# Building the token map of a mixture-of-experts layer on chip, and turning round the router product

### Which function is being tuned?

```python
xn = _layernorm(x, axis=-1)
x = x + attention(xn, W, gamma, beta, eta, lam_logit) + ffn(xn, router_weight, w1, w2)

def ffn(x, router_weight, w1, w2):
    logits = x @ router_weight                       # [4096, 8]
    probs = softmax(logits)
    _, topk_idx = top_k(probs, 2)
    routing_map = one_hot(topk_idx, E).sum(axis=1)
    local_probs = probs * routing_map
    y1, y2 = split(einsum('th,ehf->tef', x, w1), 2, axis=-1)
    g = silu(y1) * y2
    o = einsum('tef,efh->teh', g, w2)
    return einsum('teh,te->th', o, local_probs)
```

### Which lines change?

Two parts. The logits are formed for four tiles at once, with the 128x8 router block stationary and 512 tokens moving (8 products), copied to SBUF and turned back by four small transposes; `xnt` grows to two buffers of 4096 columns over the key tiles. The map no longer goes through DRAM: for each of the 64 columns of positions VectorE builds a one-hot row of the position's low 7 bits and one of its tile number, the latter multiplied by the payload, and TensorE sums 64 products of the two into PSUM, already in the layout that the gathers want. The loads of the key tiles now stand behind the last logits product; `wt_sb` has a semaphore of its own.

```diff
-            e.dma_start(out=wt_sb[...], in_=d_wt[...]).then_inc(const_ld, 16)
+            e.dma_start(out=wt_sb[...], in_=d_wt[...]).then_inc(wt_ld, 16)
...
-        k_load(0)
-        k_load(1)
-        e.wait_ge(map_dma, MAP_ALL)
-        e.wait_ge(map_v, 1)
-        e.dma_start(out=mapb[0:NT, :], in_=d_map[:, :].rearrange("(j r) o -> j (r o)", r=128)).then_inc(
-            map_ld, 16)
-        for c in range(2, NCH):
+        e.wait_ge(lgt_mm, NTIL // 4)
+        for c in range(NCH):
             k_load(c)
...
-        def logits(t):
-            for bk in range(2):
-                e.wait_ge(ntp_ev, 2 * t + bk + 1)
-                for jj in range(4):
-                    dc = 4 * bk + jj
-                    m = mm(pb[7][:, 8 * t:8 * t + 8], par(xnt, t)[:, 128 * dc:128 * dc + 128],
-                           rwt[:, 8 * dc:8 * dc + 8], start=(t == 0 and dc == 0), stop=(dc == 7),
-                           skip_group_check=True)
+        def logits(g):
+            if g >= 2:
+                e.wait_ge(lgt_ev, g - 1)
+            e.wait_ge(ntp_ev, 8 * (g + 1))
+            for dc in range(8):
+                m = mm(pb[6 + g % 2][0:8, 0:512], rwt[:, 8 * dc:8 * dc + 8],
+                       xnt[g % 2][:, 512 * dc:512 * dc + 512], start=(dc == 0), stop=(dc == 7),
+                       skip_group_check=True)
+            m.then_inc(lgt_mm, 1)
+
+        def logits_back(g):
+            e.wait_ge(lgt_ev, g + 1)
+            for q in range(4):
+                t = 4 * g + q
+                m = mm(pb[4][:, 8 * t:8 * t + 8],
+                       lgT[0:8, 512 * (g % 2) + 128 * q:512 * (g % 2) + 128 * q + 128], ident[0:8, 0:8],
+                       is_transpose=True, start=(t == 0), stop=(t == NTIL - 1), skip_group_check=True)
             m.then_inc(log_mm, 1)
...
-        e.wait_ge(map_v, 3)
-        mm(pb[6][:, 0:128], tokm[:, :], ident[:, :], is_transpose=True, ...)
-        mm(pb[6][:, 128:256], pm[:, :], ident[:, :], is_transpose=True, ...).then_inc(map_t, 1)
-        e.wait_ge(rt_v, 57)
-        e.wait_ge(map_v, 8)
+        for n in range(NOH):
+            e.wait_ge(oh_ok, 3 * (n + 1))
+            for k in range(OH):
+                m = mm(pb[6][:, 0:2 * NT], oh_lo[n % 2][:, 128 * k:128 * k + 128],
+                       oh_v[n % 2][:, 2 * NT * k:2 * NT * k + 2 * NT],
+                       start=(n == 0 and k == 0), stop=(n == NOH - 1 and k == OH - 1),
+                       skip_group_check=True)
+            m.then_inc(map_t, 1)
+        e.wait_ge(rt_v, RTV)
+        e.wait_ge(map_v, 5)
...
+        for n in range(NOH):
+            if n >= 2:
+                e.wait_ge(map_t, n - 1)
+            k0 = OH * n
+            e.tensor_tensor(oh_hi[n % 2][:, :].rearrange("p (k j) -> p k j", j=NT),
+                            jt[:, :].unsqueeze(1).to_broadcast([128, OH, NT]),
+                            phi[:, k0:k0 + OH].unsqueeze(2).to_broadcast([128, OH, NT]),
+                            OP.is_equal).then_inc(oh_ok, 1)
+            e.tensor_tensor(oh_lo[n % 2][:, :].rearrange("p (k r) -> p k r", r=128),
+                            row[:, :].unsqueeze(1).to_broadcast([128, OH, 128]),
+                            plo[:, k0:k0 + OH].unsqueeze(2).to_broadcast([128, OH, 128]),
+                            OP.is_equal).then_inc(oh_ok, 1)
+            e.wait_ge(oh_ok, 3 * n + 1)
+            e.tensor_tensor(oh_v[n % 2]..., oh_hi[n % 2]..., pay[:, 2 * k0:2 * k0 + 2 * OH]...,
+                            OP.mult).then_inc(oh_ok, 1)
...
+        def logits_out(g):
+            e.wait_ge(lgt_mm, g + 1)
+            if g >= 2:
+                e.wait_ge(log_mm, g - 1)
+            e.activation(lgT[0:8, 512 * (g % 2):512 * (g % 2) + 512], pb[6 + g % 2][0:8, 0:512],
+                         AF.Identity, bias=zcol[0:8, :], scale=onecol[0:8, :]).then_inc(lgt_ev, 1)
...
-        for k in range(2 * NTIL):
-            e.indirect_dma_start(d_map[0:NT * 128, 0:2], GIOA(posi[:, k:k + 1], 0),
-                                 pay[:, 2 * k:2 * k + 2], None).then_inc(map_dma, 16)
...
-        e.wait_ge(rt_v, 59)
-        e.wait_ge(par_v, 9)
-        e.wait_ge(log_mm, NTIL)
+        e.wait_ge(rt_v, RTV)
+        e.wait_ge(map_t, NOH)
+        e.wait_ge(log_mm, NTIL // 4)
```

More of the change, by code:

```diff
@@ L26 @@
 NYV = 10
+OH = 8
+NOH = 2 * NTIL // OH
 GIOA = IndirectOffsetOnAxis
@@ L59, in build_nc @@
     d_jt = nc.dram_tensor("jt", [128, NT], F32, kind="ExternalInput").ap()
+    d_row = nc.dram_tensor("row", [128, 128], F32, kind="ExternalInput").ap()
     d_pay = nc.dram_tensor("pay", [128, 4 * NTIL], F32, kind="ExternalInput").ap()
     d_xnscr = nc.dram_tensor("xnscr", [L, D], F32, kind="Internal").ap()
-    d_map = nc.dram_tensor("map", [NT * 128, 2], F32, kind="Internal").ap()
     d_y = nc.dram_tensor("y", [L + 128, D], F32, kind="ExternalOutput").ap()
@@ L79, in build_nc @@
     dmask = sal("dmask", [128, 128])
+    mask = sal("mask", [128, 128])
+    tms = sal("tms", [128, 128])
     iotac = sal("iotac", [128, 4])
@@ L88, in build_nc @@
     pay = sal("pay", [128, 4 * NTIL])
-    posi = sal("posi", [128, 2 * NTIL], dt=I32)
     widx = [sal(f"widx{k}", [128, NT], dt=I32) for k in range(4)]
@@ L104, in build_nc @@
     wt_sb = sal("wt_sb", [128, 8192])
+    KT_AT = alloc_ptr[0]
     kt = [sal(f"kt{i}", [128, 1024]) for i in range(2)]
+    XA_AT = alloc_ptr[0]
     xaT = sal("xaT", [128, 1024])
@@ L111, in build_nc @@
     gus = sal("gus", [128, 2048])
+    S_AT = alloc_ptr[0]
     s_sb = sal("s_sb", [128, 512])
@@ L134, in build_nc @@
     xnr = sal("xnr", [128, 4096])
-    xnt = sal("xnt", [128, 2048])
-    mask = sal("mask", [128, 128])
-    tms = sal("tms", [128, 128])
     ones = sal("ones", [128, 128])
@@ L141, in build_nc @@
     thr = sal("thr", [128, 32])
+    row = sal("row", [128, 128])
+    lgT = sal("lgT", [8, 1024])
     jt = sal("jt", [128, NT])
@@ L163, in build_nc @@
     posf = sal("posf", [128, 64])
+    posi = sal("posi", [128, 64], dt=I32)
+    plo = sal("plo", [128, 64])
+    phi = sal("phi", [128, 64])
     nt8 = sal("nt8", [128, 8])
@@ L172, in build_nc @@
     wbase = sal("wbase", [128, NT])
-    mapz = sal("mapz", [128, 2 * NT])
     P0_END = alloc_ptr[0]
[L177 to L180, removed]
+    xnt = [sal("xnt0", [128, 4096], at=KT_AT), sal("xnt1", [128, 4096])]
+    assert alloc_ptr[0] <= S_AT
+    oh_lo = [sal("oh_lo0", [128, OH * 128], at=XA_AT), sal("oh_lo1", [128, OH * 128])]
+    oh_hi = [sal("oh_hi0", [128, OH * NT]), sal("oh_hi1", [128, OH * NT])]
+    oh_v = [sal("oh_v0", [128, OH * 2 * NT]), sal("oh_v1", [128, OH * 2 * NT])]
+    assert alloc_ptr[0] <= S_AT
+    tok1 = sal("tok1", [128, NT], at=YB_AT)
     isz = sal("isz", [128, NT])
-    assert alloc_ptr[0] <= YB_AT + 4096
     assert max(P0_END, END) <= 229300, (P0_END, END)
@@ L188, in S @@
         return es.enter_context(nc.semaphore(name))
-    c0_ld, const_ld, par_v, par_s, y_init = S("c0_ld"), S("const_ld"), S("par_v"), S("par_s"), S("y_init")
+    c0_ld, const_ld, wt_ld, par_v, par_s, y_init = S("c0_ld"), S("const_ld"), S("wt_ld"), S("par_v"), S("par_s"), S("y_init")
     xr_ld = [S(f"xr_ld{i}") for i in range(4)]
@@ L195, in build_nc @@
     st_v, sd_s, rsd_v, xn_v = S("st_v"), S("sd_s"), S("rsd_v"), S("xn_v")
-    ntp_mm, ntp_ev, log_mm = S("ntp_mm"), S("ntp_ev"), S("log_mm")
+    ntp_mm, ntp_ev = S("ntp_mm"), S("ntp_ev")
+    lgt_mm, lgt_ev, log_mm = S("lgt_mm"), S("lgt_ev"), S("log_mm")
     rt_v, rt_s, rt_t = S("rt_v"), S("rt_s"), S("rt_t")
-    map_zv, map_z, map_dma, map_ld, map_v, map_t = (S("map_zv"), S("map_z"), S("map_dma"), S("map_ld"),
-                                                    S("map_v"), S("map_t"))
+    oh_ok, map_t, map_v = S("oh_ok"), S("map_t"), S("map_v")
     kt_ld = [S("kt_ld0"), S("kt_ld1")]
@@ L251, in piece @@
         return q % RING, 16 * (q // RING + 1)
+    RTV = 62
     def n_x(t, h):
@@ L263, in n_g @@
         return 2 + 5 * t + (1, 2, 4)[c]
-    MAP_ALL = 16 * 2 * NTIL
     NC0 = 16 * 4
-    LDC = 16 * (8 + 12)
+    LDC = 16 * 13
+    LDW = 16 * 8
     def sync_program(e):
@@ L281, in sync_program @@
                          (revi8, d_revi), (etain, d_eta), (lmlin, d_lml), (gbg, d_gam), (gbb, d_bet),
-                         (thr, d_thr), (jt, d_jt), (pay, d_pay)):
+                         (thr, d_thr), (jt, d_jt), (row, d_row), (pay, d_pay)):
             e.dma_start(out=dst[:, :], in_=src[:, :]).then_inc(const_ld, 16)
@@ L287, in sync_program @@
             e.dma_start(out=wt_sb[:, 1024 * i:1024 * i + 1024],
-                        in_=d_wt[128 * i:128 * i + 128, :]).then_inc(const_ld, 16)
+                        in_=d_wt[128 * i:128 * i + 128, :]).then_inc(wt_ld, 16)
         for i in range(8):
@@ L339, in tensor_program @@
                 m.then_inc(ntp_mm, 1)
-            if t >= 1:
-                logits(t - 1)
-        logits(NTIL - 1)
+            if t >= 4 and t % 4 == 1:
+                logits(t // 4 - 1)
+            if t >= 4 and t % 4 == 3:
+                logits_back(t // 4 - 1)
```

(95 more changed lines are left out.)

### What did one profiled run look like?

How to read it: one execution, slowest core, us unless ns; L and a number is a source line. 1 busy time by engine, 2 the same in 40 slices (tenths; PEclk the granted TensorE clock), 3 DMA queues, 4 the chain that set the end, 5 groups by cost and what they waited for, 6 DMA issues and landing times.

```text
span 6040.4 us, 59055 instructions; the slowest of 8 cores (6029.0 to 6040.4 us)
## 1 busy us (share of the span) xinstructions
PE 5817.7 (96%) x22559; PEld 3363.6 (56%) x22559; DVE 1126.0 (19%) x1646; ACT 713.4 (12%) x964; POOL 1528.0 (25%) x1554
## 2 busy tenths in 40 slices
PE   9159999999999999999999999999999999999999
PEld 8125555555555555555555555555555555555544
DVE  4101112211112111111221111111111222111100
ACT  3001111101111111111111111111111111011100
POOL 1412222222222222222222222222222222222332
PEclk9999999999999999999999999999999999999999
DMA  7997667667767667767766777676776776667997
GB/s 227 151 166 235 229 225 248 226 225 234 233 225 232 230 230 231 236 229 230 241 227 228 230 227 234 228 235 226 236 236 223 238 236 228 228 231 227 292 312 247
DMA packets 229206, 1397.02 MB, mean 231 GB/s; under 512 B 28513, under 2 KB 29224, under 8 KB 110520
## 3 DMA queue, kind: packets, MB, share of 16 engines
q0 software_dynamic: 215776, 1336.65, 68.6%
q1 hardware_dynamic: 13160, 56.60, 4.4%
HBM read 1322.23 MB, written 88.22 MB: 234 GB/s over the span
## 4 chain that ended last, share of the span: by engine, by line
PE 96%; another core or an unknown queue 2%; DMA 1%; DVE 0%; issue 0%; SPq 0%; ACT 0%; POOL 0%; DVEq 0%; POOLq 0%; ACTq 0%
PE pb L402 45%; PE pb L419 23%; PE pb L495 11%; PE pb L446 7%; PE pb L468 2%; PE pb L459 2%; PE pb L378 2%; PE pb L324 1%; PE pb L366 1%; PE pb L479 1%; PE pb L336 1%; DMA xnscr<-xnr 1%; PE pb L437 0%; DMA mapb<-map 0%; DMA xr<-x 0%
## 5 line engine op out<-in xcount | busy, mean ns | idle before, releaser
L402 PE MATMUL pb<-ring,xT 128*128 128x512 f32 (+1 forms) x6816 | 2758.7, 558 | 0.2 <-ACT xT L834 0.2
L402 PEld LDWEIGHTS pb<-ring,xT 128*128 128x128 f32 x6816 | 1271.8, 190 | 1276.9 <-issue 1007.8
L419 PE MATMUL pb<-ring,gT 128*128 128x512 f32 x3124 | 1412.7, 605 | 0.0
L939 POOL DMA_INDIRECT ring<-w1ab,widx x568 | 534.7, 941 | 1944.9 <-PE pb L419 1572.3
L419 PEld LDWEIGHTS pb<-ring,gT 128*128 128x128 f32 x3124 | 590.0, 194 | 671.0 <-issue 667.1
L939 POOL DMA_INDIRECT ring<-w2ab,widx x355 | 335.9, 946 | 1403.4 <-PE pb L402 1361.1
L495 PEld LDWEIGHTS pb<-w_t,gus 128*128 128x128 f32 x5120 | 594.4, 192 | 54.4 <-issue 45.9
L495 PE MATMUL pb<-w_t,gus 128*128 128x64 f32 x5120 | 589.0, 273 | 0.0
L686 DVE TENSOR_TENSOR g_t<-sil,pb 128x512 f32<-128x512 f32 (+1 forms) x213 | 137.1, 644 | 2126.9 <-PE pb L402 2115.4
L939 POOL DMA_INDIRECT ring<-w1c,widx x284 | 297.6, 1048 | 690.8 <-PE pb L402 621.5
L446 PE MATMUL pb<-wt_sb,xaT 128*128 128x512 f32 x1024 | 444.7, 592 | 0.0
(11 more groups left out here) (137 smaller groups left out, 2486.7 us busy)
## 6 DMA issues: line engine op xcount, KB each, us to landing
xr<-x SPq DMA_DIRECT2D x32, 512.0 KB, 5.2
xnscr<-xnr POOLq DMA_DIRECT2D x32, 512.0 KB, 6.0
kt<-xnscr SPq DMA_DIRECT2D x32, 512.0 KB, 6.5
y<-yb POOLq DMA_DIRECT2D x32, 512.0 KB, 8.7
ring<-w1ab,widx POOLq DMA_INDIRECT x568, 6.7
ring<-w2ab,widx POOLq DMA_INDIRECT x355, 6.4
ring<-w1c,widx POOLq DMA_INDIRECT x284, 7.6
wt_sb<-wt SPq DMA_DIRECT2D x8, 512.0 KB, 13.9
```

Source lines behind the costliest of these rows:

```text
L402: m = mm(bnk[:, 0:width], xT[t % 2][:, 128 * dc:128 * dc + 128], ring[r][:, width * jj:width * jj + width], start=(dc == 0), stop=(dc == 7 ...
L419: m = mm(pb[2 + hh][:, 0:512], gT[:, 128 * fj:128 * fj + 128], ring[r][:, w0:w0 + 512], start=(fj == 0), stop=(fj == NFJ - 1), skip_group_ ...
L939: e.indirect_dma_start(ring[q % RING][:, 0:cols], None, d_wtab[tab][0:TABROWS[tab], :], GIOA(widx[tab][:, t:t + 1], 0), element_offset=off ...
```

### What were the times without the change?

| | before |
|---|---|
| time, 3 runs | median 6059.78 us (lowest 6054.68) |
| profiled execution, time | 6042.22 us |
| its span on the slowest core | 6040.4 us |
| TensorE busy, whole span | 5817.7 us (96%) |
| first stage, 60 to 100 us: PE, DVE, ACT busy of 40 us | 40.00, 19.04, 14.57 us |
| the same stretch: share of the DMA engines, GB/s | 0.66, 210 |
| 220 to 240 us: PE busy of 20 us; DMA share, GB/s | 0.00; 0.92, 105 |
| load of a tile of x: issue to landing | 5.2 us |
| store of a tile to xnscr: issue to landing | 6.0 us |

### Faster or slower?

Change in run time: -1.3%.

| | before | after |
|---|---|---|
| undisturbed executions | 6054.68, 6059.78 us | 5971.75, 5977.50, 5978.10 us |
| ratio of them | | 0.9866, 95% interval 0.9837 to 0.9894 |
| median of four executions | 6174.74 us | 6020.66 us |
| profiled execution: time, spans by core | 6042.22; 6029.0 to 6040.4 us | 5978.10; 5941.0 to 5976.2 us |
| first product of the main loop, mean of 8 cores (least, most) | 367.3 us (360.1, 374.4) | 277.9 us (274.6, 280.1) |

The medians hold executions in which one die ran at a lower clock, which befalls both kernels, so the ratio is the figure to use: the change makes the kernel 1.3% faster, about 80 us.

The account below looks back on a forecast made before the run. TensorE was taken to bound the whole kernel, with only the start shrinking: the loop starts about 88 us earlier, an unfilled ring gives back a few, so 6058 us becomes 5975 us, range 5935 to 6010.

Parts of the forecast that it names:

- Only the start can shrink; the loop stays: Whole kernel: the change leaves the TensorE-bound main loop alone, so only the time before its first product, at 374 us, shrinks.
- Logits at 1.1 us a tile, 3.5 us a tile in all, done near 135 us: First stage: eight products of about 0.56 us per four tiles; 3.5 us a tile replaces 5.0, ending logits 40 to 45 us earlier.
- The one-hot rounds take 27 us, and the map is ready near 195 us: Behind the logits: eight rounds of three VectorE operations, 3.3 us each, replace scatters (88.5 us to landing) and reload (11.45 us).
- The copy, not the map, sets the new start: Before the main loop: the copy of x into y is queued ahead of the first key tiles and decides when they land.
- The copy is issued 35 us earlier but is lengthened by the gathers; key tiles at 275 to 290 us: DMA before the loop: copy issued some 35 us earlier, weight gathers share its engines; key tiles and weights at 275 to 290 us.
- The loop starts 88 us earlier: Main loop start: it starts in earnest about 88 us earlier, taking the kernel from 6058 us to 5975 us, 1.4% less.
- a ring not filled ahead: Main loop: a ring not filled ahead at the earlier start gives back a few of the 88 us.

### Why the sum of the prediction nearly held and several of its steps did not

The forecast was 5975 us in a range of 5935 to 6010 us. The undisturbed executions took 5971.75, 5977.50 and 5978.10 us, a ratio of 0.9866 (0.9837 to 0.9894) to those of before. The median of four executions, 6020.66 us, lies above the range: time lost to a lower granted clock had no term in the sum (see behind the steps). That the sum hit the undisturbed times is luck: errors of about 20 to 30 us in its steps cancelled.

The main cause, which the runs show: the map of rows is made on chip, in 28 us (184.6 to 212.8 us), where before 64 scatters of small packets stood in line with a 17.3 MB copy of x into y, took 88.5 us each to land (12.2 us with the copy left out), and a reload of 11.45 us followed. With that part of the change alone the main loop starts 72 us earlier (295.4 in place of 367.3 us) and the kernel takes 5992.45 us beside 6053.01 and 6060.08; with the logits alone the loop starts 8 us earlier and the kernel takes 6038.69 us. Both together: 89 us. The loop then lasts the same 5666 us as before on the cores at full clock.

Step by step:

1. **Only the start can shrink; the loop stays.** Right on the cores at full clock: 6040.4 - 374.45 and 5945.8 - 279.85 are both 5666 us.
2. **Logits at 1.1 us a tile, 3.5 us a tile in all, done near 135 us.** Wrong, the term was mis-sized. The trace counts such an fp32 product as two instructions (before: 512 for 256 products of the logits), and I took eight at 0.56 us where there are 16 at 0.49: 7.81 us for four tiles, 1.95 us a tile and not 1.1. Besides, TensorE idles while VectorE and ScalarE prepare the next tiles (21.5 us of waits for the normalized tile between 20 and 160 us), so a tile takes 4.3 us, and the logits end at 161.8 us, 14 us earlier than before (175.9 us) in place of 40 to 45.
3. **The one-hot rounds take 27 us, and the map is ready near 195 us.** The first half is right: eight rounds of 745, 1219 and 1335 ns, 28 us from end to end. (Worked out by elements, 0.75 us for 568 gives 3.6 us a round and not the 3.3 that the forecast put down; the measured sum is 3.3.) They began later because of step 2: the map was ready at 212.8 us, 51 us behind the logits, where the forecast left 60.
4. **The copy, not the map, sets the new start.** Right, and shown: with the copy left out of the changed kernel the first product stands at 237.0 us in place of 277.9, and the row gather lands 15 us after its issue in place of 56. What landed last was this gather (277.9 us) and not the key tiles (268.3 us).
5. **The copy is issued 35 us earlier but is lengthened by the gathers; key tiles at 275 to 290 us.** Both halves were wrong and cancelled. It was issued 17 us earlier (130.8 in place of 147.5 us). And it was not lengthened but shortened: from its issue to the key tiles behind it 168 us passed before (147.5 to 315.8) and 138 us after (130.8 to 268.3). The missing term is that the scatters also slowed the copy, as the copy slowed them. The last piece of the copy took 155.4 us to land before, 168.5 with the new logits but still the scatters, and 124.6 with the map made on chip and the old logits, beside gathers.
6. **The loop starts 88 us earlier, and a ring not filled ahead gives back a few.** It starts 89.4 us earlier in the mean of the cores; nothing was given back, as the loop at full clock lasts as long as before.

What the sum did not have at all, a term that it put at nothing: in the profiled execution of after, four of the eight cores (2, 3, 4 and 5) ran nearly all of the first 160 us of the loop at a granted clock of 0.81, the others at 1.00. Here core 2 and core 6 of the kernel after, 280 to 440 us (busy us of PE, PEld, DVE, ACT, POOL; granted clock; DMA share; GB/s):

```profile
280.00:440.00 160.00, 160.00 (x487) 86.78 (x488) 17.01 (x24) 13.31 (x19) 29.73 (x31) 0.81 0.58 194
```

```profile
280.00:440.00 160.00, 160.00 (x639) 92.24 (x640) 26.09 (x36) 16.57 (x23) 35.43 (x37) 1.00 0.72 235
```

In the same time, both without a gap, core 2 does 487 instructions and core 6 does 639; sixteen instructions of 512 columns take 8.40 us on core 2 and 6.87 on core 6. The slow four have a loop of 5696 to 5697 us in place of 5666 to 5669 and end at 5971.5 to 5976.2 us, the others at 5941.0 to 5949.0: about 30 us on the slowest core, whose time is the metric. In all three undisturbed executions of after some pair or pairs of cores end so late (4 and 5 in one, 0 and 1 in another). It is not an effect of the change alone: one of the undisturbed executions of before has cores 2 and 3 at 6058 and 6054 us and the others at 6030 to 6042. The profiled execution of before, 6042.22 us, has none of it, its timed ones, 6054.68 and 6059.78 us, lie above that. So the start gives 89 us, and the metric shows about 80. Why a pair is caught in one execution and not in the next stays open. The Trainium skill, "TensorE: Matmul & The Clock Gate", describes under "Seeing it yourself" a limiter of the peak current that grants 13/16 of the clock (0.8125) once three cores of a die run dense products, a third state beside 1.2 and 2.4 GHz. The level agrees with the trace, but here it holds a pair of cores of a die and ends after some 160 us while the load goes on, where the page has the whole die for as long as the load lasts.

On the queue, the Trainium skill, "DMA: Bandwidth & Descriptors", states under "Queues, rings and completion order" that a DMA engine goes round the queues that have work, packet by packet. By that rule many small packets beside a few large ones each wait for a large one. The measured 88.5 and 12.2 us for the same scatters with and without the copy agree with it, and so do the counts: from 200 to 280 us of before the scatters' queue passed 226 packets and the copy's 230, and with the copy left out the scatters' queue passed 1984. The packets' order itself no run here shows.

### What carries over to other kernels?

A transfer with nobody waiting for it (here a 17.3 MB copy that is first needed tens of us later) still sets a start, if it stands in the DMA engines in front of what is waited for: look at what the engines move in the stretch where every compute engine is idle, and compare its GB/s with that of the transfers you wait for (166 to 177 beside 309). Many scatters of a few bytes lose most beside such a copy (88.5 us to land in place of 12.2) and lengthen it too; making the table on chip cost 28 us of VectorE and TensorE time and brought the loop forward by 72 us. Before a matrix product is priced by a row, divide the row's count by the number of products in the code: here two instructions stand for one, except for transposes. And before a part is credited with its own saving, read how much of it arrives: 15 us of faster logits moved the start by 8 us while the scatters stood behind them.

### What did the runs show of the hardware that I had not expected?

- The pace of the first stage of before does not follow the granted clock of TensorE. Between 60 and 100 us core 0 has a granted clock of 0.50 and core 3 one of 1.00, and both do 193 instructions, busy throughout; the products of 8 columns take 352 ns on both. The stretch of core 0, then that of core 3 (columns as above):

```profile
60.00:100.00 40.00, 40.00 (x193) 40.00 (x193) 19.01 (x40) 14.62 (x24) 4.25 (x8) 0.50 0.68 211
```

```profile
60.00:100.00 40.00, 40.00 (x193) 40.00 (x193) 19.04 (x40) 14.57 (x25) 4.25 (x8) 1.00 0.66 210
```

  Five of eight cores keep 0.50 (1.2 GHz) there, although the engine is never idle; in the main loop, by contrast, 0.81 in place of 1.00 stretched sixteen instructions of 512 columns from 6.87 to 8.40 us.
- Two streams of DMA slow each other out of proportion: the scatters take 88.5 us beside the copy and 12.2 us without it, and the last piece of the copy takes 155.4 us beside the scatters and 126.8 us beside the gathers of 8 weight pieces and two row tiles. The tail of the scatters, 1427 packets from 310 to 340 us, keeps the engines counted as full at 12 GB/s when the copy is over.
- A stage that was made faster by 15 us upstream of the scatters gave 8 us downstream of them (the kernel with the new logits alone; means of the cores).
